# Spreading four heads' vectors from eight high/low rows, centring x ahead of its scale, and new fillers and orders

### Which function is being tuned?

```python
def _layernorm(x): return (x - mean(x)) / sqrt(var(x) + 1e-5)

def _gat_heads(x, adj, W, a):                 # W: [H,F,O], a: [H,2*O]
    Wh = einsum('bnf,hfo->bhno', x, W)
    f1, f2 = einsum(Wh, a[:, :O]), einsum(Wh, a[:, O:])
    e = leaky(f1[:, :, :, None] + f2[:, :, None, :])          # 0.01
    attn = softmax(where(adj > 0, e, -1e9))
    return einsum('bhnm,bhmo->bhno', attn, Wh)

# x: [32,256,256] f32, adj: [256,256]
h = relu(_layernorm(x))
o = elu(_gat_heads(h, adj, W_heads, a_heads))                 # 4 heads of 256
o = elu(_gat_heads(concat(o), adj, W_out, a_out))             # "merge"
y = relu(o @ w1 + b1) @ w2 + b2 + o
x = x + _layernorm(y) * gamma + beta
h = relu(_layernorm(x))
# "last": one head of 128, slope 0.2; its output beside its values
Wh = h @ W; x = x + concat([attention(Wh, adj, a), Wh])
```

### What does the change do?

`a_heads` is loaded twice, into rows 0 to 3 and rows 4 to 7. VectorE makes the high part of the eight rows, and then a row set with the high part above and the rest below. A selecting matrix made by GpSimd has ones in row h and row h + 4 for head h; four products with it, of the type fp32r, spread the vectors. For graph 0, and for the last stage of every graph, x is only centred before it is turned; the scale rstd is applied to what `whole`, `fcol` and `last_values` leave in PSUM. The fillers ahead of `turn_x` go from 6 products to 13 (`keep_clock` 5, 0, 6, 4), with 3 + 3 more between `turn_x m1` and `turn_x m0`, and 1 + 3 ahead of `whole 1 0`; `keep_clock 2` (5 products) ahead of the last turns goes, and 5 come after the last product. All orders and bank places are new.

```diff
-IDLE_PRODUCTS = (5, 1, 5)
+IDLE_PRODUCTS = (7, 3, 1, 5, 2, 2, 2, 3, 3)
 TENSOR = {            # by first graph's place
-    keep_clock 1, keep_clock 0, spread_a 3, 1, 0, 2, turn_x m1, turn_x m0,
-    whole 0 1, whole 1 1, fcol, whole 0 0, row h3, h2, h1, turn_x (g 1), whole 1 0, values 2 (g 1)
+    keep_clock 5, 0, 6, 4, turn_x m1, spread_a 0, keep_clock 8, 1, spread_a 1, 2, 3, turn_x m0,
+    whole 0 1, whole 0 0, whole 1 1, fcol, keep_clock 2, turn_x (g 1), row h1, h3, h0,
+    keep_clock 7, row h2, whole 1 0, values 1 (g 1)
...
-    "keep_clock 2": (136,),
-    "turn last m1": (None, None, None, 138),
-    "turn last m0": (None, None, None, 139),
+    "turn last m0": (None, None, None, 143),
+    "turn last m1": (None, None, None, 144),
+    "attend last m0": (None, None, None, 145),
+    "attend last m1": (None, None, None, 146),
+    "keep_clock 3": (147,),
 VECTOR = {            # by place
-    stats x m1, aggregate x m1, var_eps x m1, stats x m0, aggregate x m0, var_eps x m0,
-    norm_x m1, norm_x m0, fold_heads 0 0, 0 1, 1 1, 2 0, 3 0, 2 1, 3 1, 1 0
+    stats x m1, aggregate x m1, high_a, centre_x m1, split_a, stats x m0, var_eps x m1,
+    aggregate x m0, fold_heads 0 1, centre_x m0, fold_heads 0 0, 1 1, var_eps x m0, fold_heads 1 0
...
-        a_rows = sb("a_rows", [P, 2 * D])
+        a_rows, a_part = sb("a_rows", [2 * H, 2 * D]), sb("a_part", [2 * H, 2 * D], F32R)
+        a_split = sb("a_split", [2 * H, 2 * D], F32R)
+        less_high = sb("less_high", [2 * H, 1])
+        of_head = sb("of_head", [2 * H, H, P], F32R)
...
             load(x_in[0][:], graph_rows(x, 0), x_loaded[0])
+            load(a_rows[0:H, :], a_heads, loaded_a)
...
+            nc.gpsimd.memset(of_head[:].bitcast(F32), 0.0).then_inc(selected, 1)
+            for part in range(2):
+                pool.wait_ge(selected, 1 + part)
+                nc.gpsimd.affine_select(out=of_head[:], in_=of_head[:].bitcast(F32), compare_op=ALU.not_equal, fill=1.0, base=-H * part,
+                                        pattern=[[-1, H], [0, P]], channel_multiplier=1).then_inc(selected, 1)
...
             def whole_keep(i, m):                                   # ScalarE
+                act.wait_ge(*ln_rstd.half("rsqrt x", 0, m))
                 act.wait_ge(*whole_made.whole(f"whole {i} {m}", 0))
-                hi_copy(val_whole[:, m, 2 * i * D:2 * (i + 1) * D], bank(f"whole {i} {m}", 0), whole_kept)
+                nc.scalar.activation(val_whole[:, m, 2 * i * D:2 * (i + 1) * D], bank(f"whole {i} {m}", 0), ACT.Identity,
+                                     scale=rstd["x"][:, 0, m:m + 1]).then_inc(whole_kept.on["act"], 1)
...
+            def high_a():
+                dve.wait_ge(loaded_a, 32)
+                nc.vector.tensor_copy(a_part[:], a_rows[:]).then_inc(a_high.on["dve"], 1)
+            def split_a():
+                dve.wait_ge(*a_high.whole("high_a", 0))
+                nc.vector.scalar_tensor_tensor(out=a_split[:], in0=a_part[:].bitcast(F32), scalar=less_high[:, 0:1], in1=a_rows[:],
+                                               op0=ALU.mult, op1=ALU.add).then_inc(a_divided.on["dve"], 1)
...
+            def centre_x(g, m):
+                dve.wait_ge(*ln_chain.whole(ln_name("aggregate", "x", m), g))
+                dve.nop(nofuse=True)
+                nc.vector.tensor_scalar(xn[g % 2][:, m, :], x_in[g][:, m, :], moments["x"][:, g, m, 0:1], None,
+                                        ALU.subtract).then_inc(xn_done.on["dve"], 1)
...
-                normalise(g, "x1", m, x1[g], x1n[g % 2], x1n_done)
+                dve.wait_ge(*ln_chain.whole(ln_name("aggregate", "x1", m), g))
+                dve.nop(nofuse=True)
+                for at in halves_of(m):
+                    nc.vector.tensor_scalar(x1n[g % 2][:, at, :], x1[g][:, at, :], moments["x1"][:, g, at, 0:1], None,
+                                            ALU.subtract).then_inc(x1n_done.on["dve"], 1)
...
             def keep_clock(i):
                 freed(pe, f"keep_clock {i}", 0)
+                if i == 1:
+                    pe.wait_ge(x_loaded[0], 16)
...
-                quarter = slice(P // H * h, P // H * h + 1)
                 freed(pe, f"spread_a {h}", 0)
-                pe.wait_ge(loaded_a, 16)
-                nc.tensor.matmul(bank(f"spread_a {h}", 0), ones[quarter, :], a_rows[quarter, :], start=True, stop=True
+                pe.wait_ge(*a_divided.whole("split_a", 0))
+                pe.wait_ge(selected, 3)
+                nc.tensor.matmul(bank(f"spread_a {h}", 0), of_head[:, h, :], a_split[:], start=True, stop=True
                                  ).then_inc(a_spread.on["pe"], 1)
```

More of the change, by code:

```diff
@@ L29 @@
 MERGE_ORDER = ('h1', 'h2', 'h0', 'h3')
-IDLE_PRODUCTS = (5, 1, 5)
+IDLE_PRODUCTS = (7, 3, 1, 5, 2, 2, 2, 3, 3)
 TENSOR = {
-    "keep_clock 1": (0,),
+    "keep_clock 5": (0,),
     "keep_clock 0": (1,),
[L37 to L89, removed]
-    "keep_clock 2": (136,),
-    "turn last m1": (None, None, None, 138),
-    "turn last m0": (None, None, None, 139),
-    "attend last m1": (None, None, None, 140),
-    "attend last m0": (None, None, None, 141),
@@ new lines @@
+    "keep_clock 6": (2,),
+    "keep_clock 4": (3,),
+    "turn_x m1": (4, None, None, None),
+    "spread_a 0": (5,),
+    "keep_clock 8": (6,),
+    "keep_clock 1": (7,),
+    "spread_a 1": (8,),
+    "spread_a 2": (9,),
+    "spread_a 3": (10,),
+    "turn_x m0": (11, None, None, None),
+    "whole 0 1": (12,),
+    "whole 0 0": (13,),
+    "whole 1 1": (14,),
+    "fcol": (15, None, None, None),
+    "keep_clock 2": (16,),
+    "turn_x": (None, 17, 36, 61),
+    "row h1": (18, 35, 51, 74),
@@ new lines @@
+    "row h3": (19, 34, 56, 83),
+    "row h0": (20, 39, 55, 72),
+    "keep_clock 7": (21,),
+    "row h2": (22, 41, 53, 78),
+    "whole 1 0": (23,),
+    "values 1": (None, 24, 44, 71),
+    "values 2": (None, 25, 46, 68),
+    "values 0": (None, 26, 54, 70),
+    "values 5": (None, 27, 48, 65),
+    "turn h2": (28, 60, 75, 91),
+    "values 3": (None, 29, 45, 79),
+    "values 4": (None, 30, 49, 67),
+    "attend h2": (31, 64, 84, 100),
+    "turn h1": (32, 47, 66, 96),
+    "turn h3": (33, 43, 81, 98),
@@ new lines @@
+    "attend h1": (37, 50, 73, 101),
+    "turn h0": (38, 57, 69, 86),
+    "attend h3": (40, 52, 88, 103),
+    "attend h0": (42, 62, 77, 92),
+    "merge 0": (58, 82, 93, 108),
+    "merge 1": (59, 85, 94, 107),
+    "row merge": (63, 89, 97, 111),
+    "turn merge": (76, 95, 104, None),
+    "attend merge": (80, 99, 106, None),
+    "ffn_up": (87, 102, 109, None),
+    "ffn_down": (90, 105, 112, None),
+    "turn_x1": (110, 116, 128, None),
+    "last_values 0": (113, 121, 131, 138),
+    "last_values 1": (114, 122, 133, 139),
@@ new lines @@
+    "turn merge m0": (None, None, None, 115),
+    "row last": (117, 124, 134, 141),
+    "turn merge m1": (None, None, None, 118),
+    "attend merge m0": (None, None, None, 119),
+    "attend merge m1": (None, None, None, 120),
+    "ffn_up m0": (None, None, None, 123),
+    "ffn_up m1": (None, None, None, 125),
+    "ffn_down m0": (None, None, None, 126),
+    "ffn_down m1": (None, None, None, 127),
+    "turn last": (129, 130, 140, None),
+    "attend last": (132, 137, 142, None),
+    "turn_x1 m0": (None, None, None, 135),
@@ L153 @@
[L153 to L163, removed]
@@ L164 @@
-    "turn_hi last m1": (None, None, None, 176),
-    "turn_hi last m0": (None, None, None, 177),
+    "whole_keep 0 0": (5,),
+    "whole_keep 0 1": (6,),
+    "whole_keep 1 1": (7,),
+    "w_hi 0 0": (8,),
+    "x_hi": (None, 9, 36, 69),
+    "scores h1": (10, 32, 53, 91),
+    "scores h3": (11, 31, 59, 103),
+    "scores h2": (12, 41, 70, 92),
+    "scores h0": (13, 39, 58, 84),
+    "exps h2": (14, 60, 74, 101),
+    "exps h1": (15, 40, 64, 96),
+    "whole_keep 1 0": (16,),
+    "value_hi 2": (None, 17, 47, 80),
@@ new lines @@
+    "value_hi 1": (None, 18, 44, 87),
+    "exps h3": (19, 33, 89, 116),
+    "value_hi 0": (None, 20, 61, 82),
+    "turn_hi h2": (21, 67, 90, 113),
+    "exps h0": (22, 50, 66, 94),
+    "value_hi 3": (None, 23, 52, 93),
+    "value_hi 5": (None, 24, 49, 75),
+    "scale h3": (25, 37, None, None),
+    "value_hi 4": (None, 26, 51, 81),
+    "elu_exps h2": (27, 76, 102, 124),
+    "turn_hi h1": (28, 46, 77, 120),
+    "clip h2": (29, 78, None, 129),
+    "turn_hi h3": (30, 42, 100, 125),
+    "elu_exps h1": (34, 57, 98, 127),
@@ new lines @@
+    "turn_hi h0": (35, 65, 83, 108),
+    "elu_exps h3": (38, 62, 109, 131),
+    "elu_exps h0": (43, 71, 97, 114),
+    "o_hi 1": (45,),
+    "clip h0": (48, 73, None, None),
+    "scale h0": (None, 54, None, None),
+    "split_hi h2": (55, None, 105, None),
+    "split_hi h3": (56, None, 112, None),
+    "merge_keep 0": (63, 99, 117, 135),
+    "merge_keep 1": (68, 104, 118, 134),
+    "scores merge": (72, 110, 121, 137),
+    "exps merge": (79, 115, 126, 139),
+    "split_hi h0": (None, 85, 107, None),
@@ new lines @@
+    "split_hi h1": (None, 86, None, None),
```

(298 more changed lines are left out.)

245 lines of the change are left out of this document (26 added, 219 removed).

### What does the profiler show before the change?

The page is one execution under the profiler, slowest core; times in us unless marked ns, Lnnn a source line. Parts: engine busy times, 40 slices in busy tenths (PEclk is TensorE's granted clock), DMA queues, the critical chain, the costliest instruction groups (busy, mean ns, idle before and its releaser), DMA issues.

```text
span 139.4 us, 3024 instructions; the slowest of 8 cores (138.1 to 139.4 us)
## 1 busy us (share of the span) xinstructions
PE 132.7 (95%) x914; PEld 122.7 (88%) x914; DVE 119.4 (86%) x444; ACT 104.5 (75%) x287; POOL 24.3 (17%) x36
## 2 busy tenths in 40 slices
PE   7899999999999999999999999999999999999880
PEld 7278989998999999999999999999999999987660
DVE  0699799999998999899999899959899689999640
ACT  4080599999999989999999779487930688894840
POOL 2346203000837000000000000000531301333000
PEclk9999999999999999999999999999999999999998
DMA  4999854000000000000000000000000000000412
GB/s 116 200 284 330 209 123 101 0 2 2 0 5 0 0 0 5 0 0 2 0 7 0 0 0 5 0 0 0 0 5 2 0 2 0 0 5 0 151 70 83
DMA packets 5063, 5.96 MB, mean 43 GB/s; under 512 B 948, under 2 KB 3380, under 8 KB 5048
## 3 DMA queue, kind: packets, MB, share of 16 engines
q1 hardware_dynamic: 5040, 5.77, 15.1%
q10 hardware_dynamic: 8, 0.01, 0.0%
HBM read 4.73 MB, written 1.05 MB: 41 GB/s over the span
## 4 chain that ended last, share of the span: by engine, by line
PE 92%; DMA 2%; DVE 2%; issue 1%; ACT 0%; DVEq 0%; ACTq 0%
PE ps L1466 41%; PE ps L1510 8%; PE ps L1580 7%; PE ps L1635 5%; PE ps L1656 5%; PE ps L1550 5%; PE ps L1538 5%; PE ps L1491 4%; PE ps L1679 3%; PE ps L1531 3%; DMA x_in<-in_x 2%; PE ps L1569 2%; PE ps L1668 1%; PE ps L1650 1%; PE ps L1460 1%
## 5 line engine op out<-in xcount | busy, mean ns | idle before, releaser
L1466 PE MATMUL ps<-Wo_lo,cat_hi 128*128 128x258 f32 x64 | 18.4, 287 | 0.0
L1466 PE MATMUL ps<-Wo_hi,cat_hi 128*128 128x258 f32 x64 | 18.1, 283 | 0.0
L1466 PE MATMUL ps<-Wo_hi,cat_lo 128*128 128x258 f32 x64 | 18.1, 283 | 0.0
L968 ACT ACTIVATE work<-work,row_min_h 128x256 f32<-128x256 f32 x32 | 16.1, 528 | 0.0
L1002 ACT ACTIVATE work<-ps 128x512 f32<-128x512 f32 (+1 forms) x21 | 12.3, 587 | 4.7 <-PE ps L1538 3.2
L873 POOL TENSOR_TENSOR rstd_y<-var_eps_y,half_neg 128x2 f32<-128x2 f32 (+1 forms) x5 | 3.3, 661 | 65.0 <-DVE var_eps_y L1253 65.0
L1262 DVE CUSTOM_DVE_ANT_0 work<-work,mask_first 128x256 f32<-128x256 f32 x36 | 13.5, 418 | 1.2 <-ACT work L961 1.2
L1466 PE MATMUL ps<-probsT_lo,val_hi 128*128 128x256 f32 x48 | 14.3, 297 | 0.0
L1303 DVE SCALAR_TENSOR_TENSOR work<-work,ps 128x512 f32<-128x512 f32 (+1 forms) x21 | 13.6, 652 | 0.5 <-ACT work L1008 0.3
L961 ACT ACTIVATE work<-ps,fcol_heads 128x256 f32<-128x256 f32 x32 | 13.6, 506 | 0.0
L1466 PE MATMUL ps<-probsT_hi,val_hi 128*128 128x256 f32 x48 | 13.4, 279 | 0.0
(11 more groups left out here) (153 smaller groups left out, 388.1 us busy)
## 6 DMA issues: line engine op xcount, KB each, us to landing
x_in<-in_x SPq DMA_DIRECT2D x4, 256.0 KB, 7.0
work<-in_L_gnn_W_heads SPq DMA_DIRECT2D x4, 256.0 KB, 5.9
work<-in_L_gnn_W_out SPq DMA_DIRECT2D x3, 256.0 KB, 7.6
out<-x_in SPq DMA_DIRECT2D x3, 256.0 KB, 2.0
adj_sb<-in_adj SPq DMA_DIRECT2D x1, 256.0 KB, 7.6
y_centred<-in_L_gnn_W_out SPq DMA_DIRECT2D x1, 256.0 KB, 10.8
late<-in_L_gnn_a_out SPq DMA_DIRECT2D x1, 256.0 KB, 10.9
Wu<-in_L_gnn_w SPq DMA_DIRECT2D x1, 256.0 KB, 8.5
```

The costliest lines, as they stand in the source:

```text
L968: nc.scalar.activation(probs_of(n, g)[:, m, :], probs_of(n, g)[:, m, :], ACT.Exp, scale=-1.0, bias=row_min[n][:, g, m:m + 1], accum_out=ro ...
L1466: ins = nc.tensor.matmul(out_ap, l, r, start=first and i == 0, stop=final and i == 2)
```

### How fast was the old version?

| | |
|---|---|
| median of 3 runs | 140.97 us |
| the profiled execution | 141.16 us, span 139.4 us on the slowest core |
| spans of the 8 cores | 138.1 to 139.4 us |
| PE busy | 132.7 us (95%), 914 instructions |
| DVE busy | 119.4 us (86%), 444 instructions |
| ACT busy | 104.5 us (75%), 287 instructions |
| POOL busy | 24.3 us (17%), 36 instructions |
| chain that ended last | PE 92%, DMA 2%, DVE 2%, issue 1% |

### Did it help?

Change in run time: +0.81%.

The changed kernel takes 142.37 us (median of 6 runs; the kernel before 141.19 beside it), a ratio of 1.0081 with an interval of 1.0054 to 1.0107: about 1.15 us slower, where 1.2 us faster was forecast. One of the six runs fell in a slower state of the chip (158.9 us) and is left out of the ratio.

What follows compares the result with a forecast made beforehand. TensorE was taken to bound the kernel. From 140.97 us, 0.9 off at the start and 0.3 for the tail and centring without the reciprocal root gave 139.8 us, range 138.8 to 141.1.

Steps and rivals of the forecast that it cites:

- TensorE bounds the kernel, the middle keeps its time: Whole kernel: TensorE busy 95% of the span, 92% of the chain; the middle, its products unchanged, should keep its time.
- The pace rises before the `whole` steps and gives back most of 2.1 us: Start: two `whole` steps take 5.74 us against 3.66 at the later pace; near-gapless TensorE work returns most of 2.1.
- The change takes away the one-row products: Start: the one-row products and the 0.56 us wait for the norm of x go from TensorE.
- `whole` begins 0.7 to 1.4 us later: Start: two added VectorE steps, about 1 us, delay `whole` past 7.89 us, partly won back; net start gain about 0.9.
- More fillers bring the pace, and that is a gain: Start: 13 and then 6 filler products from 0.98 us raise TensorE's pace before `whole`; net start gain about 0.9 us.
- 0.3 us in the tail: Tail: 1.12 us of fillers leave the chain, softmax close behind; 0.3 us counted with centring without the reciprocal root.
- The way to a slower kernel, 141.9 us: Start: pace still rises only at about 11 us, `whole` 1 us later, folds late for `fcol`; chance of slower 0.15.

### Why was the prediction wrong?

The main cause: `whole`, the first large products, begins 2.6 us later (9.87 us against 7.29, means of the cores), because the spread of the heads' vectors and 12 filler instructions stand between the two turns of x in TensorE's queue; the faster pace gives back only 1.25 us of it. Before, the spread's four products ran while VectorE still made the norm of x, a time in which TensorE had to wait anyway. TensorE on core 4 of the kernel before:

```profile
3.84 2.09 PE L1474 MATMUL ps<-a_rows,ones 1*128 1x512 f32 x8
7.69 5.94 PE L1580 MATMUL ps<-work,h1T 128*128 128x256 f32 x16
```

In the changed kernel more fillers fill that time, and the spread comes behind the first turn; it needs two VectorE steps on the eight rows that end only at 5.60 us. From the first turn to `whole` TensorE now takes 3.55 us instead of 1.20 on the slowest cores, 1.31 of it in the spread and 1.54 in the fillers. Moving the spread behind the first turn in the kernel before, and nothing else, made it take 142.78 us, a ratio of 1.0127. Putting the old one-row spread back ahead of both turns in the changed kernel, with no filler steps between the turns, no fillers ahead of the last `whole` step and the second centring ahead of the first fold, made it take 140.7 us with 6 fillers ahead and 140.5 with 13, 1.7 and 1.9 less than the changed kernel's 142.37.

Point by point:

- "TensorE bounds the kernel, the middle keeps its time": right. From the first product of graph 1's values to the end the two kernels take 120.3 and 119.9 us.
- "The pace rises before the `whole` steps and gives back most of 2.1 us": right in kind. Every instruction of these steps takes 379 to 383 ns in the changed kernel, and three steps take 5.35 us, where before two took 5.94 on the slowest core and the third 1.97. But the 2.1 us were the slowest core's loss. In the mean of the cores the two steps took 5.11 us before (3.65 to 6.07), and at the fast pace they take 3.69, so there was 1.4 to win. The 4 fillers ahead of the last `whole` step, which the sum left at nothing, take part of it: without them the time fell from 142.62 to 142.22 us, with few fillers elsewhere.
- "The change takes away the one-row products": read as a relief of TensorE. They were not a cost but filled a wait. With the old one-row spread in the place of the new one the time was 142.19 us, about that of the changed kernel, so the exchange of one spread for the other, with its two VectorE steps (0.38 and 0.73 us), does not explain the loss.
- "`whole` begins 0.7 to 1.4 us later": this is the step that failed. It begins 2.6 us later. The estimate counted VectorE's work (about 1 us for the two steps on eight rows, and they took 1.11) and not TensorE's own queue: fillers until 6.90 us with x centred at 4.94, then the first turn, and behind it a spread product, 12 filler instructions, three more spread products and the second turn. 2.6 us later and 1.25 given back leave the 1.3 us that the first `values` step is late; the forecast had some 1 us later and 2 given back.
- "More fillers bring the pace, and that is a gain": the first half holds, the second does not. With 13 fillers instead of 6 and the old spread ahead of the turns the kernel took 140.5 against 140.7 us, ratios of 0.9962 and 0.9961; in the changed kernel itself fewer fillers gave 142.62 and 142.22 us. In the kernel before, 13 fillers cost 1.1 us (142.16 us): what two fast `whole` steps gave was lost when `fcol` waited 1.15 us for VectorE's folds, and on six cores the third `whole` step then fell back to the slow pace.
- "0.3 us in the tail": everything behind the first `values` step gives back 0.3 us, so the size fits. The 1.12 us of fillers that left the chain were mostly replaced: TensorE's waits from 120 us on are 0.8, 0.6 and 0.5 us instead of 0.5 and 0.4. Which part is the tail's alone was not separated.
- The way to a slower kernel, 141.9 us, was named with a wrong mechanism, a pace that rises only at 11 us. It rose near 6.8 us on the slowest core, at the first turn (the 26 filler instructions ahead take 421 ns each but for the first, those behind it 275); the loss came with the fast pace in hand.

Not settled: how the 1.9 us between the changed kernel and the one with 13 fillers and the old spread in front divide among the place of the spread, the 6 filler products (12 instructions) between the turns, the second centring ahead of the first fold, and the 4 fillers ahead of the last `whole` step, which alone account for about 0.4 us. The 12 instructions were never taken out alone; by their 1.54 us in the queue they may weigh as much as the spread. Nor was the eight-row spread tried ahead of both turns; its VectorE steps end at 5.60 us, and the fillers in the changed kernel last longer than that.

### What carries over to other kernels?

Before an operation is counted as saved, look at what its engine would do in its stead: here a spread of 2.1 us filled a wait and cost nothing, and putting it behind its neighbour made the kernel 1.8 us slower. When work on a second engine is put ahead of a product, the product's place in its own queue moves too, and all that stands behind it. Filler products are paid for with the work they delay; count both, and look whether the next engine (here VectorE with the folds) can follow before counting a faster pace as gain. An empty step that still waits for its buffer is not empty: two such steps held TensorE for 2.41 us. And where the cores differ, price a step by all of them: the 2.1 us of the slow pace were one core's, the mean was 1.4.

### What did the runs show of the hardware?

The spread's eight instructions of one-row products (four f32 products) lasted 2.09 us at the slow pace, and the four eight-row products in their stead 2.07. Where one of the four one-row products stood apart, in the changed kernel with the old spread in the new one's place, it alone took 1.12 us at the fast pace and the three others together 1.13; eight-row ones took 0.50 for one and 0.96 for three. The rows lie 32 partitions apart in the first case and share eight partitions in the second. The Trainium skill, "TensorE: Matmul & The Clock Gate", Part 3, has that small products in different row tiles run at the same time in the array. The trace agrees, 1.12 us for one and 1.13 for three.

The pace of TensorE differs by core in one and the same run. In the kernel before, the instructions of `whole` took 634 ns on core 4 until about 12 us, while on core 1 the granted clock was 0.99 from 4 to 8 us and 0.58 from 8 to 12; core 6 never needed more than 462 ns for one. The Trainium skill, "TensorE: Matmul & The Clock Gate", Part 1, says that "the default state is throttled, and activity releases the throttle". The traces agree: behind 26 filler instructions in a row all eight cores of the changed kernel ran the `whole` steps at 379 ns an instruction. The profile's granted clock is 1.00 in stretches before the first rise in which instructions take 634 instead of 379 ns, so at the start of a span the lengths of like instructions are to be read, not this column. A clock that falls later does show in it: 0.50 on core 4 of the kernel before with 13 fillers, from 16.2 to 17.6 us, when the row steps took 1.49 us instead of 0.82.
